# Attention products of a query-block pair in three batches instead of four, with a ring of 13 copied blocks

### Which function is being tuned?

```python
q = (x @ Wq.T).reshape(B, S, G, rep, D)
k = (x @ Wk.T).reshape(B, S, G, D)
v = (x @ Wv.T).reshape(B, S, G, D)
scores = jnp.einsum('bqgrd,bkgd->bgrqk', q, k) * scale + bias   # bias: causal, -slope * sqrt(i - j)
attn = jax.nn.softmax(scores, axis=-1)
o = jnp.einsum('bgrqk,bkgd->bqgrd', attn, v).reshape(B, S, Hd)
return o @ Wo.T
```

### What was edited?

Each pair's products are issued in three batches instead of four, of 6, 6 and 5 steps instead of 5, 4, 4 and 4: steps 0 to 5 after the transposes of step 8, steps 6 to 10 after those of step 13, and steps 11 to 16 after step 2 of the next pair. The ring of copied blocks has 13 places instead of 10. Nothing else differs.

```diff
-BATCHES = {2: range(12, 17), 6: range(0, 4), 10: range(4, 8), 14: range(8, 12)}
+BATCHES = {2: range(11, 17), 8: range(0, 6), 13: range(6, 11)}
...
     pairs = [Pair(n) for n in range(PAIRS)]
-    TR, PR, XR = 3, 10, 2
+    TR, PR, XR = 3, 13, 2
```

### Where does the old version spend its time?

One profiled execution on the slowest core, in us unless ns is written; L12 is line 12 of the kernel. 1 busy time (PEld: TensorE's weight loads), 2 busy tenths in 40 slices (PEclk: granted clock), 3 DMA queues, 4 the chain that ended last, 5 costly groups with the idle time before them and its releaser, 6 DMA issues. The chain is left out here.

```text
span 2366.8 us, 50240 instructions
## 1 busy us (share of the span) xinstructions
PE 1929.7 (82%) x17520; PEld 1373.6 (58%) x17521; DVE 1429.5 (60%) x3146; ACT 1244.6 (53%) x2319; POOL 267.6 (11%) x468
## 2 busy tenths in 40 slices
PE   3999599898898989989889899699559999999600
PEld 1555477777777777777777777355435555555300
DVE  3553477777777777777777777467552222222255
ACT  1222488888888888888888888011142222222111
POOL 0000000000000000000000000000011111111175
PEclk7999799999999999999999999799659999999955
DMA  6543311121201212111102110466652222222278
GB/s 246 165 147 119 95 49 44 29 62 26 62 28 42 60 28 55 35 44 44 44 26 62 33 37 11 148 212 212 223 176 80 80 80 82 82 84 80 84 202 255
DMA packets 129443, 217.22 MB, mean 92 GB/s; under 512 B 17404, under 2 KB 68604, under 8 KB 126472
## 3 DMA queue, kind: packets, MB, share of 16 engines
q1 hardware_dynamic: 88936, 124.49, 17.7%
q0 software_dynamic: 14976, 44.06, 6.4%
q10 hardware_dynamic: 25344, 46.15, 5.5%
HBM read 141.20 MB, written 73.42 MB: 91 GB/s over the span
## 5 line engine op out<-in xcount | busy, mean ns | idle before, releaser
L746 PE MATMUL a_t<-a_idn,a_xs 128*128 128x128 f32 x4352 | 632.8, 277 | 76.4 <-ACT a_rt L691 71.9
L669 ACT ACTIVATE a_xs<-a_xs,a_mn 128x1664 f32<-128x1664 f32 (+15 forms) x512 | 613.5, 1199 | 98.2 <-DVE a_mn L620 96.2
L620 DVE CUSTOM_DVE_ANT_0 a_xs<-a_s,a_dist 128x1024 f32<-128x1024 f32 (+7 forms) x512 | 503.7, 988 | 253.5 <-PE a_s L721 250.6
L746 PEld LDWEIGHTS a_t<-a_idn,a_xs 128*128 128x128 f32 x4352 | 497.2, 141 | 191.4 <-ACT a_rt L691 76.2
L721 PE MATMUL a_s<-a_kp,a_qp 128*128 128x512 f32 (+3 forms) x1280 | 448.8, 416 | 51.9 <-DVE a_mn L620 32.8
L685 ACT ACTIVATE a_pt<-a_t 128x512 f32<-128x512 f32 x704 | 396.1, 586 | 134.9 <-PE a_t L746 134.3
L758 PE MATMUL a_o<-a_pt,v_all 128*32 128x128 f32 x8704 | 290.7, 275 | 0.0
L630 DVE COPY a_pt<-a_t 128x512 f32<-128x512 f32 x384 | 264.1, 688 | 43.1 <-PE a_t L746 42.8
L721 PEld LDWEIGHTS a_s<-a_kp,a_qp 128*128 128x128 f32 x1280 | 205.4, 193 | 79.3 <-DVE a_mn L620 59.6
L758 PEld LDWEIGHTS a_o<-a_pt,v_all 128*32 128x32 f32 x8704 | 221.9, 109 | 48.9 <-issue 40.5
L1346 PE MATMUL e_pz<-w,e_xtt 128*128 x576 | 191.7, 476 | 35.3 <-ACT e_xtt L1394 34.7
(11 more groups left out here) (145 smaller groups left out, 1633.2 us busy)
## 6 DMA issues: line engine op xcount, KB each, us to landing
a_qp<-q_dram SPq DMA_DIRECT2D x256, 128.0 KB, 3.2
y_dram<-e_ys SPq DMA_DIRECT2D x72, 256.0 KB, 2.0
p_xt<-x SPq DMA_DIRECT2D x32, 256.0 KB, 3.1
q_dram<-p_hi ACTq DMA_DIRECT2D x32, 256.0 KB, 2.5
q_dram<-p_lo ACTq DMA_DIRECT2D x32, 256.0 KB, 2.8
a_kp<-k_dram SPq DMA_DIRECT2D x32, 256.0 KB, 5.6
o_dram<-a_os POOLq DMA_DIRECT2D x128, 64.0 KB, 1.8
g_ot<-o_dram SPq DMA_DIRECT2D x32, 256.0 KB, 4.0
```

The lines of the kernel that those rows point to most:

```text
L620: nc.vector.tensor_tensor_reduce(out=xs[:, n % XR, r, row:row + b - a], in0=sp_ps[hs % 2][:, 0:b - a], in1=dst[:, off + a:off + b], scale= ...
L669: nc.scalar.activation(xs[:, n % XR, r, a:b], xs[:, n % XR, r, a:b], ACT.Exp, scale=-1.0, bias=mn[:, n % XR, r, 1 + small:2 + small], accu ...
L746: last = nc.tensor.transpose(bank(n, b)[:, r * P:(r + 1) * P], xs[:, n % XR, r, b * P:(b + 1) * P], idn[:])
```

### How long did it take before?

| | |
|---|---|
| median of 3 runs | 2364.25 us (2364.12 to 2368.88) |
| the profiled execution, its own time | 2368.56 us |
| span of its trace | 2366.8 us |
| TensorE matmul, busy | 1929.7 us (82%) |
| TensorE weight load, busy | 1373.6 us (58%) |
| VectorE, busy | 1429.5 us (60%) |
| ScalarE, busy | 1244.6 us (53%) |
| products (L758), 8704 matmuls | 290.7 us busy |
| transposes (L746), 4352 matmuls | 632.8 us busy, 76.4 us idle before them |

### What happened to the run time?

About level: a run takes 0.46% more time than it did.

The changed kernel takes 2377.49 us (median of 6 runs, 2376.05 to 2379.36), the kernel before 2366.99 us over as many runs: a ratio of 1.0046, 95% interval 1.0033 to 1.0059. It is slower by 10.5 us. The profiled execution has a span of 2377.6 us, against 2366.8. The granted clock is 0.932 against 0.931, so the clock isn't the difference.

A forecast was written before the change was run, and what follows sets the result against it. It took TensorE as the attention stage's fullest engine, with ScalarE setting part of the pace. Half of the 0.41 us saved turn, 0.2 us per pair or 13 us, gave 2351 us, 8 times in 10 between 2326 and 2374.

The forecast's parts named there:

- half of the saved turn: Attention stage: one batch less saves one turn each way, 0.41 us per pair; half taken, 0.2 us per pair, 13 us.
- the longer batch: Batch at step 2 of each pair: grows from 1.08 to 1.30 us, 0.22 us, and is exposed there.
- The batch in a nearly even pair: Pair of even lengths: VectorE starved 0.80 us for scores, and there a freed TensorE pays.
- the batch at step 6: Pair with a long key range: this batch already hides behind ScalarE; the next transposes still waited 0.20 us for a copy.
- the ring: Ring of copied blocks: not the limit before, as the waits name no products as what a copy waited for.
- other side: ScalarE sets the pace everywhere: saved turn idle, longer batch adds 0.22 us per pair, 14 us, 2378 us; slower: chance 0.20.
- a wait of 70.1 us for ScalarE's copy: Wait for the reciprocal copy, over 61 pairs: ScalarE sets part of the pace; an earlier TensorE only waits longer there.
- the whole attention as one stage: Attention stage, some 1,220 us of the span, 18.97 us per pair: TensorE is fullest, handing work to ScalarE and VectorE.

### Why was the prediction wrong?

**The main cause of the 10.5 us.** The batch of products behind step 2 grew from five steps to six, 1.52 us instead of 1.30, in a stretch where TensorE itself all but sets the pace. With that sixth step alone put into the old four batches the kernel took 2382.54 us against 2367.1; with it alone taken out of the new three batches it took 2367.64 us, the time of before. Between ScalarE's copy of the reciprocals and its next copy of step 3 TensorE was busy 5.33 of 5.48 us in the pair looked at, and over the whole trace these stretches grew from 366.6 to 380.8 us, by 14.2; the rest of the pairs gave 2.0 us back.

**The step that failed: the sum counted half of the saved turn and nothing for the longer batch.** The prediction read 0.41 us per pair for one batch less (the turn from transposes to products and back) and took half of it, 13 us, as the whole gain. The longer batch at step 2 it called exposed, at 0.22 us per pair, yet its sum has no term for it. If the half was meant to cover both (0.41 - 0.22 = 0.19), then the sum counted the turn in full. Measured, the longer batch cost its 14.2 us and the saving stayed away. The rest of a pair, from ScalarE's copy of step 3 to its copy of the reciprocals, shrank by 2.0 us in all, 830.9 to 828.9, though it had lost a batch and a step of products. TensorE's busy time there fell by 26.6 us, 725.8 to 699.2, and its idle time rose by 24.6: its waits for ScalarE rose from 81.7 to 128.1 us, and its waits for VectorE's minima fell from 28.5 to 5.8. With the batch gone and the same steps as before in this stretch (5 at step 2, 6 and 6), the kernel took 2367.64 us, the time of before. Scores, minima, exponentials and copies run through VectorE and ScalarE in one chain there, ScalarE being busy 12.27 of some 13.5 us.

**What a turn is worth by itself stays open.** The 0.41 us is a mean over waits of the weight loads, and over those alone that show in the trace (184 and 131 of them in about 61 pairs of four batches). The change lowered these two rows by 5.6 and 2.4 us, 0.13 us per pair. With 5, 6 and 6 steps TensorE's busy time in the longer stretch fell by 14.0 us with the second batch at step 8, and by 1.6 us with it at step 6. With ScalarE copying only half of each of its blocks (two heads of four left out), three batches took 2330.77 us and four 2351.81, 0.33 us per pair less; but there idle time gave 15.4 us of the 19.8 by which the longer stretch shrank, and busy time 4.4. So no run shows 0.41 us per turn.

**VectorE belongs to that chain.** One copy moved from ScalarE to VectorE made the old four batches slower, 2374.83 us, with ScalarE's waits for minima up from 72.7 to 108.1 us. Halving VectorE's copies and not ScalarE's (again two heads of four left out of them) took the four batches to 2352.26 us; the longer stretch lost 9.6 us by it and the shorter one 7.5. So the time of the longer stretch isn't ScalarE's load alone, and that of the shorter one not TensorE's alone.

**The batch in a nearly even pair.** The prediction argued that where VectorE starved 0.80 us for scores, a freed TensorE pays. Such waits fell on the whole: VectorE's minima waited 218.1 us for scores before and 177.1 after. But its copies waited more for transposes, 79.6 us instead of 34.3, and ScalarE's copies 170.5 instead of 123.7. A starving engine wasn't yet one that sets the end. A little did come in pairs of more even lengths, as argued: the longer stretch fell by up to 0.23 us there (12.60 to 12.37 us). But where the lengths differ most it stayed or rose, by up to 0.18 us (13.17 to 13.35).

**What was right.** That the batch at step 6 hid behind ScalarE in a pair of unequal lengths: with its 1.08 us gone, the transposes of step 7 came 3.52 us behind the end of the batch at step 2 instead of 3.66. That the longer batch at step 2 is exposed at 0.22 us per pair: four, five and six steps there gave 353.0, 366.6 and 382.5 us for that stretch with four batches, 14 to 16 us a step. That the ring was no limit: 13 places alone took 2367.87 us, and the new batches with 10 places took 2377.97. The prediction's own other side (the saved turn idle, the longer batch at 14 us, 2378 us) named both terms as they were measured, and its time; it gave a slower kernel a chance of 0.20, though a wait of 70.1 us for ScalarE's copy, in which time saved ahead of it can be lost, stood among the rows. Its condition, that ScalarE sets the pace everywhere, did not hold: if it did, the longer batch would have cost nothing.

**One stage or two.** The prediction took the whole attention as one stage with TensorE as its fullest engine, though it saw ScalarE set a part of the pace. Cut by ScalarE's copies, each pair has two stretches with different limits. The Trainium skill's page Perfetto Trace Analysis, section Optimization Strategy, says that a kernel may have several regimes in which the most-contended engine changes; the trace agrees, with ScalarE busy 12.27 of 13.49 us in one stretch and TensorE 5.33 of 5.48 us in the other.

**What stays open.** Where in the longer stretch a batch stands matters in a way that none of the expectations foresaw. With batches of 5, 6 and 6 steps, the second one at step 6, where it filled a wait of TensorE, took 2375.55 us against 2367.64 at step 8; its scores came late, and ScalarE waited 89.6 us for minima instead of 35.5. And with no products behind step 2, all in the longer stretch, that stretch grew by 73.7 us and the other shrank by 67.4, for 2374.44 us. How many steps it takes before TensorE sets the pace there too is bracketed only: one more (4, 4, 4 and 5 steps, 2354.04 us) was free, two more (3, 4, 5 and 5 steps, 2356.51 us) made that stretch 16.5 us longer, part of which may be a batch that waited for its last copy.

### What carries over to other kernels?

Cut the period of a pipelined loop at an engine that alternates between busy and starved, and ask of each piece which engine sets it; here a step was worth its full price in the one piece, and a whole batch less next to nothing in the other, and an average of the two is a forecast of neither. When fewer, longer batches replace more, shorter ones, look first at the batch that stands where the others run dry: here each step in it cost 0.22 us per pair, and moving one out of it (2354.04 us) won 13 us, where removing a batch won none (2367.64 us). Put every term that the rows call exposed into the sum. A wait that a saved piece runs into counts against the saving before any share of it is hoped for.

### What did the runs show of the hardware?

The products' price was steady where TensorE all but set the pace. With four batches each step in the batch at step 2 moved that stretch by 13.5 to 15.9 us over 63 cycles, 0.21 to 0.25 us a cycle, and with three batches by 10.4 and 13.1 us; the batch's rows are 1.08, 1.30 and 1.52 us for 4, 5 and 6 steps, which is 0.22 us a step and 0.20 for the batch. With no batch there at all the stretch fell by five steps and nothing more (67.4 us), so the turn into and out of a batch, 0.41 us in the rows, didn't appear there as a cost of its own. In the other stretch no run separates a turn from the place of the batches. TensorE's busy time in the trace isn't a measure of its work alone: with the same batches in that stretch, and all but the same instructions, it was 711.8 us with a batch at step 8 and 724.2 with it at step 6.
